# Counting the rows below each pane group by group in a two-layer graph kernel

**Trace summary.** How to read it: one execution, slowest core, us unless ns; L and a number is a source line. 1 busy time by engine, 2 the same in 40 slices (tenths; PEclk the granted TensorE clock), 3 DMA queues, 4 the chain that set the end, 5 groups by cost and what they waited for, 6 DMA issues and landing times.

```text
span 529.4 us, 6738 instructions
## 1 busy us (share of the span) xinstructions
PE 503.7 (95%) x2619; PEld 286.0 (54%) x2619; DVE 256.6 (48%) x567; ACT 166.7 (31%) x312; POOL 47.1 (9%) x40
## 2 busy tenths in 40 slices
PE   3888789999999999999999999999999999999995
PEld 3554455445544544554445444545966666666665
DVE  4775666647754865576465344301142264233232
ACT  2357743432243334334423332211233032111111
POOL 5601103001200400030001000100000000000000
PEclk9989999999999999999999999999999999999999
DMA  6581181018231200210030003000549623211111
GB/s 161 109 196 27 34 341 69 0 31 297 58 152 45 71 0 21 75 31 1 23 94 1 0 19 81 19 10 25 142 128 334 238 75 90 59 50 43 55 39 40
DMA packets 23711, 43.45 MB, mean 82 GB/s; under 512 B 3280, under 2 KB 20810, under 8 KB 22907
## 3 DMA queue, kind: packets, MB, share of 16 engines
q1 hardware_dynamic: 21713, 41.53, 26.5%
q0 software_dynamic: 896, 0.90, 0.8%
q10 hardware_dynamic: 1066, 0.53, 0.3%
HBM read 24.85 MB, written 18.10 MB: 81 GB/s over the span
## 4 chain that ended last, share of the span: by engine, by line
PE 86%; DMA 6%; DVE 3%; ACT 3%; issue 1%; SPq 1%; POOL 0%; ACTq 0%; DVEq 0%
PE bank L1199 85%; DMA counts<-in_L_gnn_W1l 3%; DMA work<-z_rows 1%; ACT parts L1077 1%; DMA counts<-in_dst,counts 1%; ACT counts L1084 1%; DVE work L779 1%; DMA counts<-in_dst 1%; SPq L464 1%; DVE counts L801 1%; DVE parts L786 1%; DMA work<-in_src,chunk_index 0%; ACT counts L1062 0%; PE bank L1363 0%; ACT counts L1070 0%
## 5 line engine op out<-in xcount | busy, mean ns | idle before, releaser
L1199 PE MATMUL bank<-counts 128*128 128x500 f32 (+3 forms) x450 | 188.7, 551 | 4.1 <-ACT counts L1070 2.9
L1199 PE MATMUL bank<-counts,parts 125*128 125x500 f16 (+1 forms) x700 | 144.9, 351 | 1.3 <-ACT counts L1084 1.3
L779 DVE TENSOR_TENSOR work<-work 128x1024 f16<-128x1024 f16 (+4 forms) x164 | 108.5, 708 | 68.9 <-PE bank L1199 68.9
L1199 PE MATMUL bank<-parts,counts 125*125 125x512 f16 (+1 forms) x650 | 135.6, 371 | 0.9 <-DVE parts L786 0.9
L1084 ACT CAST counts<-bank 128x500 f16<-128x500 f32 (+1 forms) x157 | 89.5, 576 | 126.6 <-PE bank L1199 126.5
L1199 PEld LDWEIGHTS bank<-parts,counts 125*125 125x125 f16 x650 | 87.3, 136 | 49.2 <-DVE parts L786 1.8
L1199 PEld LDWEIGHTS bank<-counts 128*128 128x128 f32 (+1 forms) x450 | 75.7, 188 | 58.0 <-issue 48.6
L1199 PEld LDWEIGHTS bank<-counts,parts 125*128 125x128 f16 x700 | 61.5, 97 | 56.2 <-issue 2.9
L1199 PEld LDWEIGHTS bank<-work 128*128 128x128 f16 x625 | 48.3, 100 | 57.6 <-issue 39.1
L1199 PE MATMUL bank<-work 128*128 128x125 f16 x625 | 61.4, 222 | 3.5 <-ACT counts L1084 2.1
L1011 DVE SCALAR_TENSOR_TENSOR work<-bank,udegree,work 125x256 f32<-125x256 f32 x25 | 12.1, 483 | 77.0 <-PE bank L1199 55.0
(11 more groups left out here) (110 smaller groups left out, 210.9 us busy)
## 6 DMA issues: line engine op xcount, KB each, us to landing
counts_strips<-counts SPq DMA_DIRECT2D x2, 3125.0 KB, 12.8
counts<-counts_strips SPq DMA_DIRECT2D x1, 6250.0 KB, 22.1
z_rows<-counts SPq DMA_DIRECT2D x25, 120.0 KB
work<-z_rows SPq DMA_DIRECT2D x5, 600.0 KB
work<-residual_rows SPq DMA_DIRECT2D x25, 120.0 KB
out_dram<-work SPq DMA_DIRECT2D x25, 120.0 KB
xs<-in_x SPq DMA_DIRECT2D x6, 480.0 KB
residual_rows<-xs SPq DMA_DIRECT2D x5, 480.0 KB
```

Source lines behind the costliest of these rows:

```text
L779: return V.tensor_tensor(hot[:, at % 2, 0:pairs, :, 0:r], each, mine, ALU.is_equal)
L1199: return M.matmul(o, a, b, start=start, stop=stop)
```

**Starting point.**

| what | value |
|---|---|
| time, median of 3 runs | 532.77 us (529.93 to 533.55) |
| profiled execution, its own time | 531.27 us |
| its span in the profile | 529.4 us |
| TensorE matmul busy | 503.7 us (95%) |
| VectorE busy | 256.6 us (48%) |
| ScalarE busy | 166.7 us (31%) |
| GpSimd busy | 47.1 us (9%) |
| TensorE's share of the chain that ended last | 86% |
| DMA's share of that chain | 6% |
| mean granted TensorE clock | 0.995 of full |

**Computes.**

```python
def sage_conv(x, edge_index, Wl, bl, Wr):
    src, dst = (edge_index[0], edge_index[1])
    agg = jax.ops.segment_sum(x[src], dst, num_segments=3125)
    cnt = jax.ops.segment_sum(jnp.ones((edge_index.shape[1],), x.dtype), dst, num_segments=3125)
    agg = agg / jnp.maximum(cnt, 1.0)[:, None]
    return agg @ Wl.T + bl + x @ Wr.T
h = jax.nn.relu(sage_conv(x, edge_index, W1l, b1l, W1r))     # x [3125, 256], h [3125, 512]
out = sage_conv(h, edge_index, W2l, b2l, W2r)                # out [3125, 256]
x = _layernorm(x + out, axis=-1)
```

**Modification.**

`count_rows(rest)`, which summed groups 1 to 6 in one call of 42 matmuls, becomes `count_rows(g)`, one call of 7 matmuls for each group. In TensorE's list, groups 1 and 2 stand where all six stood, and groups 3 to 6 stand one at a time between the following products and windows. The sum of the degrees of group 0 (`G`) moves back to behind the product `U (1, 2)`. On VectorE `find_rows` for groups 1 to 6 moves from ahead of the slots of group 0 to behind its second `hot_batch`, and waits for all seven counts.

```diff
-            plan = [("C", 0), ("T", 0), ("T", 1), ("X", (0, 0)), ("X", (0, 1)), ("U", (0, 0)), ("C", 1), ("U", (0, 1)),
-                    ("R", 0), ("U", (0, 2)), ("U", (0, 3)), ("W", 0), ("W", 1), ("G", 0)]
+            plan = [("C", 0), ("T", 0), ("T", 1), ("X", (0, 0)), ("X", (0, 1)), ("U", (0, 0)), ("C", 1), ("C", 2), ("U", (0, 1)),
+                    ("R", 0), ("C", 3), ("U", (0, 2)), ("C", 4), ("U", (0, 3)), ("C", 5), ("W", 0), ("C", 6), ("W", 1)]
...
-            after = {8: [("M", 0)], 10: [("P", 0)], ...
+            after = {4: [("G", 0)], 8: [("M", 0)], 10: [("P", 0)], ...
...
-            find_rows(1, NG, 2)
             dve.wait_ge(tables_ready, 3)
             join_rows(0)
             take_slots(0)
-            for i in range(4):
-                hot_batch(0, i)
+            hot_batch(0, 0)
+            hot_batch(0, 1)
+            find_rows(1, NG, NG)
+            hot_batch(0, 2)
+            hot_batch(0, 3)
             max_piece(2)
...
-            def count_rows(rest):
-                pe.wait_ge(ones_ready, 3)
-                pe.wait_ge(below_ready, TR * (rest + 1))
-                for g in range(1, NG) if rest else (0,):
-                    for t in range(TR):
-                        ins = mm(bank[DEG][0:GS, g:g + 1], starts_below[:, t, g * GS:(g + 1) * GS], ones16[:, 0:1],
-                                 t == 0, t == TR - 1)
+            def count_rows(g):
+                if g == 0:
+                    pe.wait_ge(ones_ready, 3)
+                pe.wait_ge(below_ready, 2 * TR if g else TR)
+                for t in range(TR):
+                    ins = mm(bank[DEG][0:GS, g:g + 1], starts_below[:, t, g * GS:(g + 1) * GS], ones16[:, 0:1],
+                             t == 0, t == TR - 1)
                 ins.then_inc(rows_counted, 1)
```

More of the change, by code:

```diff
@@ L372, in first_plan @@
             rest += [("T", k) for k in range(4, WBANKS)]
-            after = {8: [("M", 0)], 10: [("P", 0)], 11: [("S", 0)], 12: [("D", 0)], 13: [("O", 0), ("S", 1)],
+            after = {4: [("G", 0)], 8: [("M", 0)], 10: [("P", 0)], 11: [("S", 0)], 12: [("D", 0)], 13: [("O", 0), ("S", 1)],
                      15: [("L", 0), ("S", 2)], 17: [("J", 0), ("S", 3)], 19: [("S", 4)], len(rest) - 1: [("R", 1)]}
```

**Effect.** Change in run time: +0.48%.

The kernel after takes 534.38 us (median of 16 runs, 533.89 to 536.22) against 531.92 us before (16 runs, 529.93 to 536.08). The ratio is 1.0048, with a 95% interval of 1.0033 to 1.0062: 2.5 us slower. The profiled execution took 535.08 us with a span of 533.2 us. Executions of the kernel before differ by over 6 us among themselves: ten of 35 further ones took 533.25 to 534.54 us at a mean granted clock of 0.998 or 0.999, and no profile shows where these lose time.

What follows compares the result with a forecast made beforehand. The prediction took the chain of late fetches, holding up VectorE and then TensorE in the first 41 us, to set the change: 532.77 plus 1.6 less some 0.8 (+0.8 us) gives 533.6 us, between 530.5 and 537.5.

Steps and rivals of the forecast that it cites:

- delay of 1.6 us: VectorE's `find_edges` waits for fetches landing near 38.5 instead of running at 36.88, and TensorE idles: 1.6 us added.
- credit of 0.8 us: TensorE's shorter wait for W1l and the less crowded load of x: some 0.8 us taken off.
- The early gain: Four count groups (1.39 us) leave TensorE's early list; by itself this does not move the end.
- The dates of the fetches: VectorE's `find_rows` waits for the sixth count, until about 24.9 us; GpSimd issues the last fetch near 34.0.
- The landing: Fetches take 4 to 5 us to land as loads thin out, so near 38.5, 1.6 us late for `find_edges`.
- The slower way: Fetches take 9.1 us, land near 43.1, hold `find_edges` 6.2 us: 539.0 us; slower by over 1% had chance 0.08.

**Why the forecast held, and where its sum was off.**

The forecast was 533.6 us, within 530.5 to 537.5: a delay of 1.6 us from the late fetches, less a credit of 0.8 us. Measured were 534.38 us. The path of the delay was forecast as it came; its size was not, and the time came close in part by luck. The forecast stood on a median of three runs (532.77 us) that lay 0.85 us above that of 16 runs (531.92); on the latter its sum gives 532.7 us, 1.7 us short.

The main cause of the measured 2.5 us (531.92 to 534.38): with `find_rows` of groups 1 to 6 behind the second pair of one-hots, the six fetches go out 8.4 us later, the last lands at 39.1 us, and VectorE, working in order, stands waiting for it ahead of the degrees that TensorE's transpose of the maxima needs. That this is the cause was shown, not argued: with only the wait moved behind the degrees, and fetches as late as ever, the kernel took 531.41 us beside 534.86 us for the changed kernel without that move; the same move in the kernel before left it at 531.66 us beside 531.92. And VectorE's half of the change alone, with all counts in one call, took 533.96 us.

Point by point:

- **The early gain is lost in waits.** The forecast said that counting moved out of TensorE's early list brings nothing by itself, as TensorE waits there for the edges of group 0 and then for W1l. It held for the edges: the rows of group 0 were transposed at 19.26 us (19.22 before), and where the second product began as early as 15.32 us (in the changed kernel with `find_edges` moved; 16.48 before), the third count behind those rows still came only at 19.40. (In the profile of the changed kernel without that move the second product began at 16.78 only, as the first took 3.51 us there and not 1.94.)
- **The dates of the fetches.** Forecast: `find_rows` at about 24.9 us, the last fetch issued near 34.0. Measured: 24.66, and 33.22 to 34.41.
- **The landing, forecast nearly right.** The forecast took 4 to 5 us from the end of the last issue to the landing, an estimate with no row of this length behind it, and so arrival near 38.5 and a `find_edges` that comes 1.6 us late. Measured were 4.7 us (34.41 to 39.09) and 2.2 us late (39.12 instead of 36.88); 0.4 of the missing 0.6 us is the later issue. The slower way that the forecast named, a landing after the whole 9.1 us and 539.0 us in all, did not come: counted from the start of the issue, as the 9.1 us are, the last fetch took 5.87 us.
- **The credit of 0.8 us, the step that failed.** The forecast subtracted a gain for the shorter wait for W1l and a less crowded load of x from the delay; its size was not worked out. That gain was there: the wait was 0.80 us instead of 2.02, TensorE ran at full clock behind it (four transposes in 0.66 us, 0.98 before) and had finished the first transposes of x behind W1l by 37.6 us. VectorE had the maxima of x 0.45 us sooner (their last step at 36.36 us, 36.81 before), which only lengthened its wait for the fetches. TensorE's gain lies on the other branch of the same meeting point. TensorE arrives early and waits for VectorE; the later branch alone sets the time, and a gain on the earlier one only lengthens the wait, here to 3.27 us. The two had to be compared, not added.
- **A cost that was left out.** The idle time that the forecast saw coming was counted only as itself. Behind it TensorE ran at half clock (0.50 granted from 41 to 43 us in the changed kernel, 1.00 before): four f32 matmuls of 500 columns took 3.68 us after a gap of 3.27 us, 3.70 after another such gap and 3.70 after one of 2.85, against 1.94 in the kernel before. That is 1.7 us more in each of these profiles; in the first of them they started 2.4 us later than before, and VectorE's copy of the scale (worked out from the maxima) came 4.1 us later. With part of the gap filled by other matmuls they took 1.95. How much of the 2.5 us of the medians this is stays open: the kernel with the gap filled took 533.64 us, ratio 1.0036 (1.0015 to 1.0057) against 1.0048 (1.0027 to 1.0069) for the changed kernel, and the two intervals overlap. That the clock counts is seen in the single executions of the filled kernel: six of 12, at a mean granted clock of 0.998, took 532.43 to 533.35 us, and the six at 0.995 or less 533.93 to 536.80, while none of 28 of the changed kernel had more than 0.996. The kernel before loses to the half clock too (granted 0.68 from 35.7 to 41 us in its profile). The two profiled executions lie on either side of the medians (531.27 under 531.92, 535.08 over 534.38), so their 3.8 us are more than the 2.5.

The delay of 2.2 us, with no credit taken off, is already near the measured 2.5 us; the forecast of +0.8 us was a third of it. The Trainium skill, in the page "TensorE: Matmul & The Clock Gate", section "What's actually happening", says that "the default state is throttled, and activity releases the throttle". The traces agree: from 35.7 to 51 us the mean granted clock is 0.78 in the kernel after, where TensorE idled 3.27 us and stretches at 1.2 and at 2.4 GHz follow, and 1.00 with the gap filled. The windows of these two (length, then busy time of TensorE matmul, its weight load, VectorE, ScalarE and GpSimd, granted clock, DMA share, GB/s), first the kernel after:

```profile
35.70:51.00 15.30, 11.79 (x55) 6.79 (x56) 7.03 (x20) 7.02 (x12) 2.45 (x2) 0.78 0.13 41
```

and with the gap filled:

```profile
35.70:51.00 15.30, 13.17 (x95) 8.43 (x94) 8.61 (x26) 8.55 (x15) 2.45 (x2) 1.00 0.15 43
```

**What to carry to other kernels.**

Before a step that starts a transfer is moved later, follow the transfer to the instruction that waits for it, and ask what stands behind that wait in the same engine's order: here an unrelated small step, on which the busiest engine hung. If the transfer has to be late, the wait can be too: moving the wait behind what others need made the late fetches free (531.41 us, beside 534.86 with the wait where it was). The Trainium skill has the rule in "DMA: Bandwidth & Descriptors", section "Rules for kernel authors" ("Issue the DMA early, do compute, wait on its semaphore late"); this change made the issue late and left the wait early, and the measured 2.5 us agree with the rule. Where two branches meet, take the later of them; do not subtract the gain of one from the delay of the other.

**What the runs showed of the hardware.**

- A fetch of the destinations (100 panes of 64) took 4.30 us from the start of its issue to its landing at 9 us in the kernel after, beside the end of the first loads; a median of 9.1 us amid the loads of x and weights in the kernel before; and 5.87 us for the last one in the kernel after, issued at 33.22 while these loads still ran (mean busy share of the DMA engines 1.06 from 33 to 34 us) and landed when they had run out (0.08 from 38 to 39).
- A gap does not always bring the half clock. Behind 2.02 us of waiting for W1l the kernel before ran with 0.68 granted; behind 1.82 us of the same wait the kernel before with `find_edges` moved ran with 1.00. Gaps of 2.85 and 3.27 us were followed by half clock in each of three profiles. What decides it for the shorter gaps was not tried.
- A product of four f32 matmuls can take 3.5 to 3.7 us and not 1.94 while the granted clock reads 1.00: the first product did so in four of seven profiles, behind a gap of 0.67 us in all. No run shows why.
